# Two chunks of a feed-forward prepared inside the attention before it, and a linear layer moved behind a projection

### What is the reference?

```python
# first layer: attention block, D = 128, FF = 512, 16 heads of 8
x = x + attn_out                       # out @ Wo + bo
x_norm2 = layer_norm(x, g2, beta2)
ffn = relu(x_norm2 @ W1 + b1) @ W2 + b2
return x + ffn
...
# second layer: after the causal attention
x = x + out @ W_o
x = x + 0.5 * (layernorm(x) @ W.T + b + layernorm(x) @ lilora_weight.T)
```

### What does the change do?

Chunks 0 and 1 of the feed-forward are normalized by VectorE, turned by TensorE (at units 44 and 46 after the last search) and copied with scale and bias by VectorE within the first attention; the feed-forward block starts with chunk 0's up layer, and ACT normalizes chunk 2 ahead of the first relu. In the last stage, TensorE runs the third batch's linear layer after the fourth batch's projection, into two other banks, and VectorE adds its result after the fourth batch's moments.

```diff
--- before.py
+++ after.py
@@ -1222,11 +1222,16 @@
             BATCHES = 3
             SPREAD = [4, 10, 19]
             PROJECT = [8, 17, 27]
-
-            def __init__(self, name, out, mid, residual, loads):
+            TURN = [44, 46]
+
+            def __init__(self, name, out, mid, residual, loads, zn, zn_t, cols):
                 self.out, self.mid, self.residual, self.loads = out, mid, residual, loads
+                self.zn, self.zn_t, self.cols = zn, zn_t, cols[:]
                 self.loads_in = sem(name + "drain_loads_in")
                 self.residual_added = sem(name + "residual_added")
+                self.normed = sem(name + "normed")
+                self.turned = sem(name + "turned")
+                self.copied = sem(name + "copied")
 
             def load_weights(self, sp):
                 self.out.load_weights(sp)
@@ -1263,6 +1268,28 @@
                         self.out.spread(pe, b)
                     if units == self.PROJECT[b]:
                         self.out.project(pe, b)
+                for c in range(2):
+                    if units == self.TURN[c]:
+                        self.turn(pe, c)
+
+            def turn(self, pe, c):
+
+                pe.wait_ge(self.normed, (c + 1) * CT)
+                pe.wait_ge(self.out.normalized, self.BATCHES)
+                for k in range(CT):
+                    last = nc.tensor.transpose(big[:, c, k * P:(k + 1) * P], self.zn[:, c, k * D:(k + 1) * D], ident[:])
+                last.then_inc(self.turned, 1)
+
+            def prepare(self, dve, c):
+                for k in range(c * CT, (c + 1) * CT):
+                    nc.vector.tensor_scalar(self.zn[:, c, (k % CT) * D:(k % CT + 1) * D], self.out.dst[:, k, :],
+                                            rstd[:, k:k + 1], shift[:, k:k + 1], ALU.mult, ALU.add).then_inc(self.normed, 1)
+
+            def copy(self, dve, c):
+                dve.wait_ge(self.loads_in, 3 * 16)
+                dve.wait_ge(self.turned, c + 1)
+                nc.vector.tensor_scalar(self.zn_t[:, c, :], bank(c), self.cols[:, -2:-1], self.cols[:, -1:],
+                                        ALU.mult, ALU.add).then_inc(self.copied, 1)
 
             def add_residual(self, dve, b):
                 x8 = self.residual[:, b * TB:(b + 1) * TB, :]
@@ -1286,8 +1313,12 @@
                 self.mid.offset(dve, 1)
                 self.out.add(dve, 2)
                 self.mid.moments(dve, 2)
+                self.prepare(dve, 0)
+                self.prepare(dve, 1)
                 self.add_residual(dve, 2)
                 self.mid.offset(dve, 2)
+                self.copy(dve, 0)
+                self.copy(dve, 1)
 
             def powers(self, pool):
                 for b in range(self.BATCHES):
@@ -1300,7 +1331,7 @@
 
 
             LOADS_AT = 4 * 2 * NG - 3
-            A, MADE = 0, 2
+            A, MADE, LATE = 0, 2, 4
 
             def __init__(self, name, lb):
                 self.out = Projection(name, lb, xs, t["a2_wo"], own_tiles=False)
@@ -1385,14 +1416,20 @@
                                                self.xn[:, b % 2, k * D:(k + 1) * D], ident[:])
                 last.then_inc(self.turned, 1)
 
+            def made_at(self, b):
+
+                return self.LATE if b == 2 else self.MADE
+
             def make(self, pe, b):
+                at = self.made_at(b)
                 pe.wait_ge(self.copied, b + 1)
                 pe.wait_ge(self.out.added, 4 if b == 3 else 3)
-                wait(pe, self.added, b)
+                if b < 2:
+                    wait(pe, self.added, b)
                 for h in range(2):
-                    nc.tensor.matmul(bank(self.MADE + h), ones_3[:], lora_b_parts[:], start=True, stop=False)
+                    nc.tensor.matmul(bank(at + h), ones_3[:], lora_b_parts[:], start=True, stop=False)
                 for k in range(TB):
-                    last = nc.tensor.matmul(big[:, self.MADE + k // 4, (k % 4) * D:(k % 4 + 1) * D],
+                    last = nc.tensor.matmul(big[:, at + k // 4, (k % 4) * D:(k % 4 + 1) * D],
                                             self.xn_t[:, b % 2, k * P:(k + 1) * P], weff[:], start=False, stop=(k % 4 == 3))
                 last.then_inc(self.made, 1)
 
@@ -1421,18 +1458,18 @@
 
             def finish_tensor(self, pe):
                 self.turn(pe, 2)
-                self.make(pe, 2)
                 pe.wait_ge(self.copied, 3)
                 self.out.spread(pe, 3)
-                pe.wait_ge(self.added, 3)
+                pe.wait_ge(self.added, 2)
                 self.out.project(pe, 3)
+                self.make(pe, 2)
                 self.turn(pe, 3)
                 self.make(pe, 3)
 
             def add(self, dve, b):
                 dve.wait_ge(self.made, b + 1)
                 x8 = xs[:, b * TB:(b + 1) * TB, :].rearrange("p t d -> p (t d)")
-                nc.vector.scalar_tensor_tensor(x8, banks(self.MADE, self.MADE + 2), 0.5, x8,
+                nc.vector.scalar_tensor_tensor(x8, banks(self.made_at(b), self.made_at(b) + 2), 0.5, x8,
                                                ALU.mult, ALU.add).then_inc(self.added, 1)
 
             def finish(self, dve):
@@ -1454,10 +1491,10 @@
                 self.add(dve, 0)
                 self.add(dve, 1)
                 self.out.invert(dve, 3)
-                self.add(dve, 2)
                 self.out.normalize(dve, 3)
                 self.out.add(dve, 3)
                 self.mid.moments(dve, 3)
+                self.add(dve, 2)
                 self.mid.offset(dve, 3)
                 self.add(dve, 3)
 
@@ -1973,12 +2010,11 @@
                 mid = Statistics(ph + "mid", ys)
                 end = Statistics(ph + "end", xs)
                 drain = Drain(ph, out, mid, xs, [(w1[:], t["a1_w1"]), (cols[:], t["a1_cols2"]),
-                                                 (w2[:], t["a1_w2"].rearrange("(k p) d -> p k d", p=P))])
+                                                 (w2[:], t["a1_w2"].rearrange("(k p) d -> p k d", p=P))],
+                              zn, zn_t, cols)
                 LAST = B - 1
                 attention(FIRST, ops, drain)
-                normed = sem(ph + "normed")
-                turned = sem(ph + "turned")
-                copied = sem(ph + "copied")
+                normed, turned, copied = drain.normed, drain.turned, drain.copied
                 up_ready = sem(ph + "up_ready")
                 relu_done = sem(ph + "relu_done")
                 down_ready = sem(ph + "down_ready")
@@ -2015,14 +2051,13 @@
                                                      bias=cols[:, f:f + 1]).then_inc(relu_done, 1)
                         out.load_sums(act, LAST)
                         act.wait_ge(drain.loads_in, 3 * 16)
-                        normalize(0)
-                        normalize(1)
-                        copy(0)
                         for c in range(CHUNKS):
-                            if c + 1 < CHUNKS:
+                            if 1 < c + 1 < CHUNKS:
                                 copy(c + 1)
+                            if c == 0:
+                                normalize(2)
                             relu(c)
-                            if c + 2 < CHUNKS:
+                            if 2 < c + 2 < CHUNKS:
                                 normalize(c + 2)
 
                     @block.tensor
@@ -2053,9 +2088,8 @@
                                                             start=(f == 0), stop=(f == NK - 1))
                             last.then_inc(down_ready, 1)
                         pe.wait_ge(drain.loads_in, 3 * 16)
-                        turn(0)
                         for c in range(CHUNKS):
-                            if c + 1 < CHUNKS:
+                            if 1 < c + 1 < CHUNKS:
                                 turn(c + 1)
                             up(c)
                             if c == 0:
```

### Where does the old version spend its time?

The page is one execution under the profiler, slowest core; times in us unless marked ns, Lnnn a source line. Parts: engine busy times, 40 slices in busy tenths (PEclk is TensorE's granted clock), DMA queues, the critical chain, the costliest instruction groups (busy, mean ns, idle before and its releaser), DMA issues. The chain is left out here.

```text
span 2118.0 us, 31875 instructions
## 1 busy us (share of the span) xinstructions
PE 1840.3 (87%) x11023; PEld 800.0 (38%) x11023; DVE 1568.5 (74%) x2703; ACT 1329.8 (63%) x2731; POOL 186.9 (9%) x426
## 2 busy tenths in 40 slices
PE   2676789999999999979666499997999999999995
PEld 1454312222222222236455344432444444444453
DVE  6997699999999999943498577675666666666652
ACT  2443638888888888866354267763666565665652
POOL 3002610000000000010000100001000000000010
PEclk9777969999999999999878699997999999999996
DMA  2000510011011011000000136642333434343301
GB/s 53 1 1 30 140 38 23 22 30 37 22 30 37 22 31 36 7 16 1 1 0 0 38 105 209 223 160 81 103 107 110 126 106 126 95 116 109 110 11 53
DMA packets 61510, 135.86 MB, mean 64 GB/s; under 512 B 15149, under 2 KB 27782, under 8 KB 53658
## 3 DMA queue, kind: packets, MB, share of 16 engines
q1 hardware_dynamic: 54534, 130.89, 20.8%
q10 hardware_dynamic: 6816, 2.95, 0.6%
HBM read 88.42 MB, written 45.38 MB: 63 GB/s over the span
## 5 line engine op out<-in xcount | busy, mean ns | idle before, releaser
L1944 ACT ACTIVATE p_probs<-banks 128x512 f32<-128x512 f32 (+3 forms) x1792 | 876.0, 553 | 336.9 <-PE banks L1833 326.5
L1895 DVE TENSOR_REDUCE p_rowmax<-banks 128x1 f32<-128x1024 f32 x512 | 603.2, 1220 | 45.8 <-PE banks L1809 31.2
L1899 DVE CUSTOM_DVE_ANT_0 p_masked_scores<-banks,p_unmasked 128x896 f32<-128x896 f32 (+7 forms) x512 | 381.0, 757 | 214.5 <-issue 186.9
L1851 PE MATMUL banks<-p_probs,p_v 128*32 128x512 f32 (+3 forms) x3584 | 433.9, 560 | 5.9 <-ACT p_outs L1910 5.2
L1833 PE MATMUL banks<-second_q,second_k 120*128 120x512 bf16 (+7 forms) x1056 | 248.7, 330 | 4.3 <-ACT p_probs L1944 4.1
L1833 PE MATMUL banks<-first_q,first_k 51*128 51x512 bf16 x704 | 236.3, 384 | 5.5 <-ACT p_probs L1944 4.0
L1809 PE MATMUL banks<-first_k,first_q 48*128 48x512 bf16 x704 | 219.6, 401 | 14.0 <-PEq L838 8.6
L1833 PE MATMUL banks<-p_q,p_k 51*128 51x512 bf16 (+8 forms) x800 | 221.1, 348 | 0.2 <-ACT p_probs L1944 0.2
L1809 PE MATMUL banks<-second_k,second_q 120*128 120x512 bf16 (+3 forms) x528 | 148.5, 340 | 14.9 <-DVE p_maxes L1899 10.0
L1809 PE MATMUL banks<-p_k,p_q 48*128 48x512 bf16 (+4 forms) x560 | 158.9, 357 | 1.6 <-DVE p_maxes L1899 1.2
L1833 PEld LDWEIGHTS banks<-first_q,first_k 51*128 51x128 bf16 x704 | 64.8, 94 | 217.7 <-ACT p_probs L1944 169.1
(11 more groups left out here) (218 smaller groups left out, 2234.2 us busy)
## 6 DMA issues: line engine op xcount, KB each, us to landing
second_q<-second_q_parts SPq DMA_DIRECT2D x66, 320.0 KB
second_k<-second_k_parts SPq DMA_DIRECT2D x66, 320.0 KB
second_k_parts<-p_parts SPq DMA_DIRECT2D x16, 768.0 KB, 3.6
second_q_parts<-p_parts SPq DMA_DIRECT2D x16, 768.0 KB, 3.5
p_q<-second_q_parts SPq DMA_DIRECT2D x30, 320.0 KB
p_k<-second_k_parts SPq DMA_DIRECT2D x30, 320.0 KB
attention_out<-p_outs SPq DMA_DIRECT2D x256, 18.0 KB
first_k_parts<-p_parts SPq DMA_DIRECT2D x16, 192.0 KB, 3.2
```

Source lines behind the costliest of these rows:

```text
L1851: last = nc.tensor.matmul(big[32 * j:32 * j + 32, OUT, c0:BANK], vs[g % SLOTS][:, kt, j, :], probs[:, n % PROBS, j, c0:BANK], start=(kt == ...
L1895: nc.vector.tensor_reduce(rowmax[:, x, at:at + 1], src[:, 0:w], AX.X, ALU.max, negate=True).then_inc(found, FOUND)
L1899: nc.vector.tensor_tensor_reduce(masked_scores[:, find_no(i, n) % FIND_SLOTS, 0:w], src[:, 0:w], unmasked[:, S - w:S], 1.0, NEG, ALU.add, ...
L1944: nc.scalar.activation(probs[:, n % PROBS, heads[u % HG], c0:BANK], big[:, score_bank(slot), c0:BANK], ACT.Exp, scale=scale).then_inc(exp_ ...
```

### How fast was the old version?

| | |
|---|---|
| time, median of 3 runs | 2123.01 us (2120.31 to 2126.08) |
| profiled execution: its own time | 2120.07 us |
| profiled execution: span | 2118.0 us |
| TensorE busy | 1840.3 us (87%) |
| VectorE busy | 1568.5 us (74%) |
| ACT busy | 1329.8 us (63%) |
| mean granted TensorE clock | 0.93 |

### What was predicted before the run?

TensorE's standstill before the feed-forward and its late last spread were taken as the limits, later chunks running at TensorE's pace. 5.2 less 0.8 gives 4.4, plus 1.7 makes 6.1 us: 2123.0 to 2116.9 us, range 2113.4 to 2120.4.

### Faster or slower?

About level: a run takes 0.26% less time than it did.

| | before | after |
|---|---|---|
| median of 20 runs each | 2122.69 us (2119.81 to 2129.67) | 2118.21 us (2112.95 to 2120.84) |
| ratio, 95% interval | | 0.9974 [0.9967, 0.9982] |
| span of the traced execution | 2118.0 us | 2116.1 us |
| mean granted TensorE clock in it | 0.93 | 0.929 |

The account below looks back on a forecast made before the run.

Parts of the forecast that it names:

- the larger chance: Whole kernel: a time within 0.3% of before was given chance 0.53, faster by over 0.3% 0.45, slower 0.02.
- Feed-forward start: Between first attention and feed-forward: up layer starts near 949, first relu near 952.8 instead of 957.3; third chunk's turn gains 5.2 us.
- Price of the turns in the attention: Inside first attention: two moved turns of 0.66 us each, partly hidden by TensorE's 0.47 us waits; charged 0.8 us.
- Tail: Last stage: spread starts 2.6 us earlier, may itself grow by about 1, moved addition may cost 0.4; net about 1.7 us.
- way to a slower end: About 2125 us if TensorE keeps the first up layer's pace (5.54 us) for further chunks and the tail's projection slows; chance 0.02.
- The 0.4 us for the moved addition: Last stage: the addition of the third batch may hold the last offset by some 0.4 us.
- Sum: Whole kernel: 4.4 us net from the feed-forward start plus 1.7 from the tail make 6.1 us.

### Why was the prediction right?

The forecast was 6.1 us less, 2116.9 us in a range of 2113.4 to 2120.4; 2118.21 us was measured, 4.5 us less, and within 0.3% of before, which had the larger chance. The main cause of the gain is the feed-forward's start: its part alone took 2119.09 us where the kernel before took 2124.34 on the same chip, a ratio of 0.9974 [0.9965, 0.9983], which is the whole change's 0.9974. With it, the third of the feed-forward's eight chunks is turned 8.3 to 9.1 us after the block opens, and without it 14.2 to 14.6.

- **Feed-forward start, forecast 5.2 us.** Right in kind, and a little low. It was argued that the first up layer could start when the block opens, but that ACT, busy with its loads and the third chunk's normalization, would hold the first relu. That is what the trace shows: the up layer starts 0.2 us after the opening, ACT reaches the relu 3.5 us after it (4.2 were charged), TensorE waits 0.25 us for it, and the third chunk's turn comes 8.4 us after it instead of 14.6. The gain was 6.2 us in that trace. Over five traces with this part and three without it, 5.1 to 6.4 us, so the 5.2 stand at the low end. The forecast did not add the 5.2 up in full: a first relu 4.5 us nearer and a wait of 0.40 us saved make 4.9; measured, the relu came 5.3 us nearer.
- **Price of the turns in the attention, forecast 0.8 us.** Measured 0.96 us: the group of scores with the two turns took 3.35 us, its neighbour 2.39. VectorE's added work was free, as argued: its eight normalizations took 2.13 us and were done 3.95 us before the first turn (939.54, 943.49).
- **Tail, forecast 1.7 us.** This is the step that failed, in size. The first product of the last batch's projection (the "spread") did come closer behind the reciprocal that it needs, 0.1 us after it instead of 2.6, as argued. The mis-sized term is the slower pace after TensorE has stood still: it was charged to the spread alone with about 1 us, and then not even in full, since the terms as written (2.6, 1 and 0.4) leave 1.2 us and not 1.7. In the trace after the change the granted clock was 0.50 from 2080 to 2090 us, and spread and projection took 7.34 us, 1.65 more than before. The projection slowed too (3.59 us against 3.18), which the forecast had only in its way to a slower end. The 0.4 us for the moved addition was needed in part: it delayed nothing in two traces and held the last offset by 0.3 us in two others, where the moved layer itself ran at half clock. The tail, from the last attention copy to the last addition, gained 0.8 us in the trace after the change; over four traces with the moved layer and no filling products it took 33.7 to 34.2 us, against 34.5 to 34.8 in three without it. With products that nobody reads run in TensorE's waits, the clock was 1.00 and spread and projection took 3.94 us, which shows that the clock was the price; the products held the spread back by 2.9 us, though, and the time came out only 0.8 us lower, within the scatter of the runs. The Trainium skill, "TensorE: Matmul & The Clock Gate", section "HAM oscillation — how this bites in real kernels", describes work that starts at the lower rate after TensorE has waited for data; these traces agree, with 7.34 us behind waits against 3.94 without them.
- **Sum.** The two errors cancel, which is luck: 5.3 and 0.8 us in the first pair of traces against 4.4 and 1.7 forecast. The measured medians gave less than the 6.1 us, 4.5 in one session and 5.7 in another; the interval of the first, 3.8 to 7.0 us, holds it.

The forecast's way to a slower end, that TensorE keeps the first up layer's slow pace for further chunks, did not come: the up layer of the second chunk took 3.79 us, as before.

One thing stays open. With only the last stage's linear layer moved, the kernel took 2120.92 us where before took 2124.34, 3.4 us less, while its trace gives that part 0.6 us. Together with the 5.25 us of the feed-forward alone that is more than the whole change gained. The executions with only that layer moved had a mean granted clock of 0.930 and those of before 0.928; how much of the 3.4 us that explains wasn't settled.

### What carries over to other kernels?

When the first work of a stage is moved into the stage before it, ask what else the first consumer's engine does at the opening: here ACT's loads and one normalization used up part of the 6.6 us by which the up layer started nearer to the opening. Look too at what comes next in that engine's list: in a second trace of the changed kernel the fourth batch's spread, which stands before the third chunk's turn, waited 0.17 us for its own reciprocal. When a step on the path is moved ahead, price it at the clock it will find: behind a wait, spread and projection cost 7.34 us and not 3.94. And differences of a few microseconds in 2100 need more than one trace, since one stretch at half clock in unchanged code cost 4.8 us, and a second trace of the changed kernel without it was only 0.3 us shorter.

### What did the runs show of the hardware that was not expected?

TensorE fell to half clock for some 10 us of dense work: in the changed kernel's first trace granted 0.51 and 0.50 from 905 to 915 us, with 4.96 and 5.00 of 5 us busy, after 3.83 of 5 us at full clock. The like stood in three of eight traces (the changed kernel, the one with filling products in the tail, and the one with only the last linear layer moved), and each time the way from the first reciprocal of the projections that are placed among the last scores to the third batch's power took 34.36 us instead of 29.56, 4.8 us more. The five others, the changed kernel's second trace among them, had full clock there. TensorE had waited 1.17 us for VectorE just before, but so it had in three of the traces without it. What sets it off stays open.

A float32 product of two 128x128 tiles took 0.234 us at full clock, where such products filled the waits of the tail, a turn of such a tile 0.13 us (1.04 us for eight in the same trace).
